# Self-attention: another order of turns, scores and the product with V inside a head, with the copies, maxima and exponentials reordered to match

### Which function is being tuned?

```python
def _attn(x, ctx, Wq, Wk, Wv, Wo, bo):
    b, n, _ = x.shape
    m = ctx.shape[1]
    q = (x @ Wq).reshape(b, n, HEADS, DHEAD)
    k = (ctx @ Wk).reshape(b, m, HEADS, DHEAD)
    v = (ctx @ Wv).reshape(b, m, HEADS, DHEAD)
    scale = DHEAD ** (-0.5)
    sim = jnp.einsum('bihd,bjhd->bhij', q, k) * scale
    attn = jax.nn.softmax(sim, axis=-1)
    out = jnp.einsum('bhij,bjhd->bihd', attn, v).reshape(b, n, INNER)
    return out @ Wo + bo
...
h = _ln(x, g1, be1)
x = _attn(h, h, Wq1, Wk1, Wv1, Wo1, bo1) + x
```

### What does the change do?

On PE, a head's work now runs in the order turn u=0, scores u=0, scores u=1, turn u=1, half product with V. On DVE the order becomes copy u=0, maximum u=0, reciprocal of the head before, maximum u=1, copy u=1, reciprocal u=0. On ACT it becomes copy u=0, exponentials u=0, copy u=1, exponentials u=1. Since the product of step g - 1 now ends an iteration, the results in lane v are taken at g = 3, 7, 11, 14 instead of 2, 6, 10, 14, and those in lane s at g = 5, 9, 13 instead of 4, 8, 12. No instruction is added or removed; the layer norm's slots stay as they are.

```diff
--- before.py
+++ after.py
@@ -289,7 +289,7 @@
 
 
     MEAN_HEAD, VARIANCE_HEAD, BIAS_HEADS = 3, 9, (11, 13)
-    KEYS_AHEAD, KEYS_HEAD, VALUES_AT = 4, H0 - 2, (0, 1)
+    KEYS_AHEAD, KEYS_HEAD, VALUES_AT, V_TAKES = 4, H0 - 2, (0, 1), {3: 0, 7: 2, 11: 4, 14: 6}
     V_BEGIN, S_BEGIN = 1 + KEYS_AHEAD // 2, 1 + KEYS_AHEAD // 2
     V_SHARE, S_SHARE = 12 + PAIRS // 2 + 1 + 2, 12 + PAIRS // 2 + 1
     v_done = lambda b: b * V_SHARE + (V_BEGIN + 12 - KEYS_AHEAD // 2 + (MEAN_HEAD + 1) // 4 + 1)
@@ -370,28 +370,36 @@
                         mm.then_inc(full, 1)
                         c.add()
 
+                def turn(g, u):
+                    e.wait_ge(p_ready, b * (H0 * UNITS) + (g * UNITS + u + 1))
+                    for j in range(2):
+                        e.wait_ge((tv_free, ts_free)[j], b * (2 * H0) + (2 * g + u))
+                        for kt in range(4):
+                            mm = e.transpose(core.banks[:, 4 + j, kt * P:(kt + 1) * P],
+                                             probs[:, 2 * (g % 2) + u, j, kt * P:(kt + 1) * P], core.ident[:])
+                        mm.then_inc(t_full, 1)
+
+                def scores(h, u):
+                    t = 2 * (h % 2) + u
+                    if h > 0:
+                        e.wait_ge(exp_done, b * (H0 * UNITS) + ((h - 1) * UNITS + (u + 1)))
+                    for j in range(2):
+                        r = DH0 * j
+                        mm = e.matmul(core.banks[:, 2 * u + j, :], q[r:r + DH0, h // 2, t * P:(t + 1) * P],
+                                      k_[r:r + DH0, h // 2, :], start=True, stop=True)
+                    mm.then_inc(s_full, 1)
+
                 for h in range(H0 + LAG):
                     g = h - LAG
-                    for u in range(UNITS):
-                        if g >= 0:
-                            e.wait_ge(p_ready, b * (H0 * UNITS) + (g * UNITS + u + 1))
-                            for j in range(2):
-                                e.wait_ge((tv_free, ts_free)[j], b * (2 * H0) + (2 * g + u))
-                                for kt in range(4):
-                                    mm = e.transpose(core.banks[:, 4 + j, kt * P:(kt + 1) * P],
-                                                     probs[:, 2 * (g % 2) + u, j, kt * P:(kt + 1) * P], core.ident[:])
-                                mm.then_inc(t_full, 1)
-                        if h < H0:
-                            t = 2 * (h % 2) + u
-                            if h > 0:
-                                e.wait_ge(exp_done, b * (H0 * UNITS) + ((h - 1) * UNITS + (u + 1)))
-                            for j in range(2):
-                                r = DH0 * j
-                                mm = e.matmul(core.banks[:, 2 * u + j, :], q[r:r + DH0, h // 2, t * P:(t + 1) * P],
-                                              k_[r:r + DH0, h // 2, :], start=True, stop=True)
-                            mm.then_inc(s_full, 1)
-                        if u == 0 and g >= 1:
-                            mix(g - 1)
+                    if g >= 0:
+                        turn(g, 0)
+                    if h < H0:
+                        scores(h, 0)
+                        scores(h, 1)
+                    if g >= 0:
+                        turn(g, 1)
+                    if g >= 1:
+                        mix(g - 1)
                     if h in VALUES_AT:
                         for t in range(2):
                             project_values(2 * VALUES_AT.index(h) + t)
@@ -438,32 +446,44 @@
                     V.add()
                 for m in range(KEYS_AHEAD, 8, 2):
                     take_key(m)
+                def take_turned(g, u):
+                    t = 2 * (g % 2) + u
+                    e.wait_ge(t_full, b * (4 * H0) + (4 * g + 2 * u + 1))
+                    e.tensor_copy(probsT[:, 0, :, t * P:(t + 1) * P],
+                                  core.banks[:, 4, :].rearrange("p (k q) -> p k q", k=4)).then_inc(tv_free, 1)
+
+                def maximum(h, u):
+                    e.wait_ge(s_full, b * (H0 * UNITS) + (h * UNITS + u + 1))
+                    e.tensor_reduce(nmax[:, 2 * (h % 2) + u, :], core.banks[:, 2 * u:2 * u + 2, :], AX.X, ALU.max,
+                                    negate=True).then_inc(nmax_ready, 1)
+
+                def reciprocal(h, u):
+                    slot = 2 * (h % 2) + u
+                    e.wait_ge(exp_done, b * (H0 * UNITS) + (h * UNITS + u + 1))
+                    e.reciprocal(rsum[:, slot, :], sums[:, slot, :]).then_inc(rsum_ready, 1)
+
                 for h in range(H0 + LAG):
                     g = h - LAG
-                    for u in range(UNITS):
-                        if g >= 0:
-                            t = 2 * (g % 2) + u
-                            e.wait_ge(t_full, b * (4 * H0) + (4 * g + 2 * u + 1))
-                            e.tensor_copy(probsT[:, 0, :, t * P:(t + 1) * P],
-                                          core.banks[:, 4, :].rearrange("p (k q) -> p k q", k=4)).then_inc(tv_free, 1)
-                        if h < H0:
-                            n = b * (H0 * UNITS) + (h * UNITS + u)
-                            e.wait_ge(s_full, n + 1)
-                            e.tensor_reduce(nmax[:, 2 * (h % 2) + u, :], core.banks[:, 2 * u:2 * u + 2, :], AX.X, ALU.max,
-                                            negate=True).then_inc(nmax_ready, 1)
-                        m = h * UNITS + u - 1
-                        if 0 <= m < H0 * UNITS:
-                            slot = m % (2 * UNITS)
-                            e.wait_ge(exp_done, b * (H0 * UNITS) + (m + 1))
-                            e.reciprocal(rsum[:, slot, :], sums[:, slot, :]).then_inc(rsum_ready, 1)
+                    if g >= 0:
+                        take_turned(g, 0)
+                    if h < H0:
+                        maximum(h, 0)
+                    if 0 < h <= H0:
+                        reciprocal(h - 1, 1)
+                    if h < H0:
+                        maximum(h, 1)
+                    if g >= 0:
+                        take_turned(g, 1)
+                    if h < H0:
+                        reciprocal(h, 0)
                     if h in VALUES_AT:
                         for t in range(2 * VALUES_AT.index(h), 2 * VALUES_AT.index(h) + 2):
                             e.wait_ge(ln.v_full, V(1))
                             e.tensor_copy(v_[:, t, 0:512], core.lane_v).then_inc(ln.v_free, 1)
                             V.add()
-                    if g >= 0 and g % 4 == 2:
+                    if g in V_TAKES:
                         e.wait_ge(ln.v_full, V(1))
-                        e.tensor_copy(q[:, g // 2 - 1, :], core.lane_v).then_inc(ln.v_free, 1)
+                        e.tensor_copy(q[:, V_TAKES[g], :], core.lane_v).then_inc(ln.v_free, 1)
                         V.add()
                     if more and g == KEYS_HEAD:
                         for m in range(0, KEYS_AHEAD, 2):
@@ -514,31 +534,38 @@
                     S.add()
                 for m in range(KEYS_AHEAD + 1, 8, 2):
                     take_key(m)
+                def take_turned(g, u):
+                    t = 2 * (g % 2) + u
+                    e.wait_ge(t_full, b * (4 * H0) + (4 * g + 2 * u + 2))
+                    e.activation(probsT[:, 1, :, t * P:(t + 1) * P],
+                                 core.banks[:, 5, :].rearrange("p (k q) -> p k q", k=4), ACT.Copy).then_inc(ts_free, 1)
+
+                def exponential(h, u):
+                    slot = 2 * (h % 2) + u
+                    e.wait_ge(nmax_ready, b * (H0 * UNITS) + (h * UNITS + u + 1))
+                    for j in range(2):
+                        last = e.activation(probs[:, slot, j, :], core.banks[:, 2 * u + j, :], ACT.Exp,
+                                            bias=nmax[:, slot, j:j + 1],
+                                            accum_out=sums[:, slot, j:j + 1])
+                    last.then_inc(exp_done, 1)
+
                 for h in range(H0 + LAG):
                     g = h - LAG
                     if g >= 0:
-                        for u in range(UNITS):
-                            t = 2 * (g % 2) + u
-                            e.wait_ge(t_full, b * (4 * H0) + (4 * g + 2 * u + 2))
-                            e.activation(probsT[:, 1, :, t * P:(t + 1) * P],
-                                         core.banks[:, 5, :].rearrange("p (k q) -> p k q", k=4), ACT.Copy).then_inc(ts_free, 1)
+                        take_turned(g, 0)
                     if h < H0:
-                        for u in range(UNITS):
-                            n = b * (H0 * UNITS) + (h * UNITS + u)
-                            slot = 2 * (h % 2) + u
-                            e.wait_ge(nmax_ready, n + 1)
-                            for j in range(2):
-                                last = e.activation(probs[:, slot, j, :], core.banks[:, 2 * u + j, :], ACT.Exp,
```

(12 more changed lines are left out.)

### Where does the old version spend its time?

The page is one execution under the profiler, slowest core; times in us unless marked ns, Lnnn a source line. Parts: engine busy times, 40 slices in busy tenths (PEclk is TensorE's granted clock), DMA queues, the critical chain, the costliest instruction groups (busy, mean ns, idle before and its releaser), DMA issues. The chain is left out here.

```text
span 6992.4 us, 73350 instructions
## 1 busy us (share of the span) xinstructions
PE 6159.2 (88%) x20442; PEld 2556.0 (37%) x20442; DVE 5108.7 (73%) x5941; ACT 3730.3 (53%) x6841; POOL 4728.1 (68%) x2199
## 2 busy tenths in 40 slices
PE   9999999988998888888888888888888888888898
PEld 4444444543443333222333222333223333323344
DVE  4444444543224999999999999999999999995623
ACT  4444444422224666666666666666666666664432
POOL 3333333222104999999999999999999999993300
PEclk9999999999999999898989998989899999989998
DMA  2000000211102323242323233333333232332000
GB/s 72 0 0 0 0 0 0 81 21 54 65 0 52 85 61 85 61 105 61 91 61 86 67 95 72 79 74 74 80 88 82 67 82 64 85 77 55 4 0 24
DMA packets 228459, 386.82 MB, mean 55 GB/s; under 512 B 46257, under 2 KB 64369, under 8 KB 225697
## 3 DMA queue, kind: packets, MB, share of 16 engines
q1 hardware_dynamic: 228128, 383.10, 22.5%
HBM read 206.48 MB, written 23.40 MB: 33 GB/s over the span
## 5 line engine op out<-in xcount | busy, mean ns | idle before, releaser
L2491 POOL TENSOR_TENSOR work<-work,weights 128x1024 f32<-128x1024 f32 x1152 | 2691.8, 2361 | 20.2 <-DMA weights<-mamba_bc 13.0
L2350 PE MATMUL banks<-work 128*64 128x512 f32 x4608 | 1368.0, 676 | 606.3 <-POOL work L2496 592.6
L2413 DVE TENSOR_TENSOR_SCAN banks<-banks,work 128x512 f32<-128x512 f32 x1296 | 1616.7, 1270 | 64.2 <-ACT banks L2460 64.2
L2460 ACT ACTIVATE banks<-work 128x512 f32<-128x512 f32 x2304 | 1497.7, 680 | 67.3 <-DVE work L2191 43.1
L2413 DVE TENSOR_TENSOR_SCAN work<-banks,work 128x512 f32<-128x512 f32 x1008 | 1264.2, 1269 | 102.1 <-ACT banks L2460 77.8
L2496 POOL TENSOR_TENSOR work<-work,weights 128x1024 f32<-128x1024 f32 x504 | 1187.7, 2357 | 91.3 <-ACT work L2083 91.3
L1923 PE MATMUL banks<-work,weights 128*128 128x512 f32 (+31 forms) x3796 | 1164.9, 458 | 3.0 <-DVE work L2164 3.0
L570 POOL TENSOR_TENSOR work<-work 128x1024 f32<-128x1024 f32 x256 | 484.0, 1893 | 803.6 <-DVE work L458 803.6
L1923 PEld LDWEIGHTS banks<-work,weights 128*128 128x128 f32 x3796 | 644.2, 192 | 621.8 <-issue 544.9
L2209 DVE TENSOR_TENSOR work<-banks,weights 128x512 f32<-128x512 f32 x1296 | 852.4, 669 | 0.0
L2350 PEld LDWEIGHTS banks<-work 128*64 128x64 f32 x4608 | 266.7, 144 | 1470.8 <-POOL work L2496 890.1
(11 more groups left out here) (309 smaller groups left out, 7288.7 us busy)
## 6 DMA issues: line engine op xcount, KB each, us to landing
weights<-mamba_bc SPq DMA_DIRECT2D x592, 256.0 KB, 5.0
work<-work SPq DMA_DIRECT2D x1160, 128.0 KB, 2.3
weights<-mamba_taps SPq DMA_DIRECT2D x5, 2048.0 KB, 7.4
weights<-cross_vo SPq DMA_DIRECT2D x16, 512.0 KB, 6.8
mamba_taps<-work SPq DMA_DIRECT2D x4, 2048.0 KB, 7.3
cross_vo<-weights SPq DMA_DIRECT2D x6, 1024.0 KB, 8.7
work<-in_conv_rows SPq DMA_DIRECT2D x16, 256.0 KB, 6.6
out_T<-X SPq DMA_DIRECT2D x8, 512.0 KB, 3.3
```

The costliest lines, as they stand in the source:

```text
L2350: mm = e.matmul(ybank[k % 2][64 * h:64 * h + 64, :], fold, ring_pair(n, j)[:, h, :], start=False, stop=(a == SP_ - 1))
L2413: e.tensor_tensor_scan(ub if by_pool(j) else da, da, ub, state[:, i:i + 1], ALU.mult, ALU.add).then_inc(scanned, 1)
L2460: e.activation(banks[:, slot_of(i), :], dt_rep[:, k % 2, h, :], ACT.Exp, scale=decay[:, f:f + 1]).then_inc(da_full, 1)
L2491: e.tensor_tensor(ring_pair(n, j), u_rep[:, k % 2], bc[:, a, 0, :].unsqueeze(1).to_broadcast([P, 2, TC]), ALU.mult) \
```

### How fast was the old version?

| | before |
|---|---|
| measured time | 6994.41 us |
| time of the profiled execution | 6994.55 us |
| its span | 6992.4 us |
| PE busy, whole span | 88% |
| a score matmul group for one unit (L390, x4) | 1.13 us busy |
| maximum of one unit (L452) | 1222 ns |
| DVE copy of a half turn (L447) | 683 ns |
| ACT copy of a half turn (L523) | 596 ns |
| one exponential (L531), four to a head | 684 ns |
| one scaling on POOL (L570), two to a head | 1893 ns |

### What was predicted before the run?

TensorE was taken as the limit, busy 387.8 of 400 us where the change acts. Terms -23.5 - 8.4 + 5.3 + 11.6 - 1 = -16 us gave 6978 us, range 6968 to 6991.

### Did it help?

About level: a run takes 0.16% less time than it did.

The kernel with the change takes 6985.24 us against 6995.42 us before (medians of 20 runs each, measured side by side): a ratio of 0.9984, 95% interval 0.9977 to 0.9991. That is 10.2 us less: clear of the spread between runs, but 0.16%, so it stays short of the edge of 0.2% from which the forecast counted a kernel as faster. The profiled execution has a span of 6983.0 us against 6992.4.

What follows compares the result with a forecast made beforehand.

Steps and rivals of the forecast that it cites:

- 0.21 us a head, 112 times: Scores back to back on TensorE in 14 iterations of 8 batches: 0.21 us off each, 23.5 us gained.
- the product that waited 1.20 us for the layer norm's scaling: Product with V, moved behind the second turn, should wait no more: 8.4 us gained over 7 batches.
- the layer norm's variance to wait about 1.65 us for lane s: At g = 9, lane s taken by a 0.59 us copy behind the second exponentials: 11.6 us lost in all.
- the layer norm's mean to wait 0.75 us for lane v: At g = 3, lane v emptied by a 0.67 us copy at the iteration's end: 7 waits, 5.3 us lost.
- VectorE's time table: In a head, second maximum ends near 4.9 us and second copy near 5.6 of 5.84 us.
- the end of a batch to gain a little: At the batch's end, costs and gains about balance, perhaps 1 us gained.
- two gains: In self-attention on TensorE: scores back to back, 23.5 us, and the product's wait for the scaling gone, 8.4 us.
- largest cost: In the layer norm's slot at g = 9, TensorE's variance waits about 1.65 us for lane s: 11.6 us.
- The fear that the chain of maxima and copies would not fit the shorter head: Each turn waits for its bank: head 6.25 us instead of 6.05, kernel 7025 us; chance of slower 0.09.

### Why the kernel became 10 us faster, and why the forecast of 16 was too high

The main cause: the two score groups of a head (one iteration h of the inner loop) now run side by side on TensorE, which is the engine that limits self-attention. A head fell from 6.05 to 5.84 us, in 14 iterations of 8 batches, about 23.5 us; waits that the new order brought, and others that it took away, brought the whole to 10. That it is the neighbourhood of the scores and not the place of the product was shown by two runs. With the product moved alone and the scores left apart, heads stayed at 6.05 us, and that kernel took 7004.04 us, 10.6 us more than before. With the scores together and the product directly behind them, the pair still took 1.91 us and the product 1.88, as after the change; that kernel was slower (7049.16 us) for another reason, a wait between its turns. The cost lies at the changes between the scores' matmuls on 64 rows and work on all 128. Weight loads on TensorE around the scores (L390 before, L388 after) of the kernel before, then of the kernel after (idle before them in brackets):

```profile
621.92 0.30 PEld L390 LDWEIGHTS banks<-work 64*128 64x128 f32 x4 [0.17 <-issue]
622.98 0.85 PEld L381 LDWEIGHTS banks<-ident,work 128*128 128x128 f32 x8 [0.76 <-POOL work L570]
```

```profile
626.78 0.30 PEld L388 LDWEIGHTS banks<-work 64*128 64x128 f32 x4 [0.17 <-ACT work L547]
627.32 0.19 PEld L388 LDWEIGHTS banks<-work 64*128 64x128 f32 x2 [0.24 <-issue]
627.75 0.19 PEld L388 LDWEIGHTS banks<-work 64*128 64x128 f32 x2 [0.23 <-issue]
628.70 0.86 PEld L378 LDWEIGHTS banks<-ident,work 128*128 128x128 f32 x8 [0.76 <-issue]
```

Inside the scores the next weights load after gaps of about 0.24 us; behind the last of them the turn's first weights come 0.76 us later. It is not GpSimd that they wait for, though the profile names it in the kernel before: its scaling had ended at 622.42, and in the kernel after the gap is the same with no releaser. Before, a head had that gap twice, now once; two score groups take 1.92 us together and 2.12 apart. The Trainium skill, TensorEngine Tiling (Array Packing), section Tiling Modes, says that changing the tiling mode drains TensorE. The trace agrees, with five changes of shape in a head before and four after, and 0.2 us between the two. A drain itself is seen in no row; what the rows show is that the gap goes with the change of shape, in either direction. In the kernel before, scores behind a projection on 128 rows (L335) have the gap, and so has the projection behind the scores; a turn (L381) behind that projection, 128 rows behind 128 rows, does not:

```profile
545.44 0.30 PEld L390 LDWEIGHTS banks<-work 64*128 64x128 f32 x4 [0.76 <-issue]
547.36 0.30 PEld L335 LDWEIGHTS banks<-weights,work 128*128 128x128 f32 x2 [0.76 <-issue]
...
553.90 0.14 PEld L381 LDWEIGHTS banks<-ident,work 128*128 128x128 f32 x1 [0.24 <-issue]
```

Behind a turn or a product the gap is shorter (0.17 and 0.39 us), so the price is not read from the gaps but from the timelines: 0.2 us. The products with V point the same way. At the end of a batch after the change two of them stand side by side, and are busy 3.67 us where two apart span 1.88 + 1.95 = 3.83:

```profile
652.74 3.67 PE L367 MATMUL banks<-work 128*64 128x256 f32 x32
```

Point by point, against the forecast of 6978 us (16 us less):

- The forecast took 0.21 us a head, 112 times, from two score groups that already stood side by side at the start of a batch (1.99 us busy instead of twice 1.13). Right: 0.21 us.
- It expected the product that waited 1.20 us for the layer norm's scaling to wait no more. Right: h=13 fell from 7.32 to 5.84 us, 8.9 us over 7 batches beyond the shorter head.
- It expected the layer norm's variance to wait about 1.65 us for lane s, the bank that ScalarE empties and whose take now stands behind the exponentials. Nearly right: the slot grew by 1.50 us, 10.5 us in all. With the take put ahead of the head's first copy and nothing else changed, the wait was gone and the kernel took 6969.71 us, ratio 0.9965 (0.9951 to 0.998).
- It expected the layer norm's mean to wait 0.75 us for lane v, the bank that VectorE empties at the end of a head. Too much: it waited 0.20. The error is in VectorE's time table: the forecast had the second maximum end near 4.9 us into the head and the second copy near 5.6, and they ended at 4.62 and 5.21. So the take of lane v ended at 5.87, just behind the 5.84 at which TensorE was ready. Worth 4 us in the kernel's favour.
- It put nothing for the start of a batch, where h=2 has no product with V yet. Its second turn (the transposes of one tile's probabilities) and the first turn of h=3 stand side by side, nothing hides the copies of the banks, and the turn waits 1.33 us, 8 times: 10.6 us, the largest miss and the step that failed. In a kernel with the product ahead of the second turn everywhere, every head had such neighbours, took 6.33 us, and the kernel 7049.16. Copying bank 4 ahead of the maximum in h=2 alone brought the wait on that bank from 1.33 to 0.44 us, but the half in bank 5 then waited 0.34 us on ScalarE, and a batch gained only 0.24 us; an order of h=2 that avoids both was not tried.
- It expected the end of a batch to gain a little (1 us in all). In the seven batches with a layer norm it lost 0.41 us each, about 2.9 us: the take of lane v waits for a product that now stands last in its iteration, and a late take of lane s holds ScalarE's copies back. The last batch gained about 0.5.
- It missed a gain: before, in the head behind the layer norm's squares, half a turn waited for ScalarE. That head fell from 6.53 to 5.84 us, 3.4 us over 7 batches beyond the shorter head.

Added up: -23.5 - 8.9 - 3.4 + 10.5 + 1.3 + 10.6 + 2.4 is -11 us; the trace has 10.45 at the end of self-attention, with 0.4 lost before the first scores, and the times have 10.2. The forecast's two gains and its largest cost were about right; what it lacked is a wait of 1.33 us at each batch's start, which steady heads do not show. That the total came within 6 us is partly luck: what it missed against the kernel (10.6 us, and 3.4 at the batches' ends) was mostly offset by what it missed in its favour (4 us at the mean, 3.4 behind the squares, 1.1 at the variance, 0.5 at the product that waited). It gave a gain beyond 0.2% a chance of 0.55; the gain measured is 0.16%. The fear that the chain of maxima and copies would not fit the shorter head did not come true: steady heads show no wait at 5.84 us.

### What carries over to other kernels?

On an engine that limits, count the changes of matmul shape in a loop and put groups of like shape side by side; price one by comparing two groups together with two apart, which a trace often has at the loop's edge. When work moves to the end of an iteration, look at every reader of what it produces and at each iteration where that work is missing: here the first heads and the layer norm's slots gave back more than half of the gain. A take that frees a bank belongs where its engine idles, not behind the longest work of the iteration: one line moved was worth 2.0 us a batch.

### What did the runs show of the hardware?

The same matmuls on the same data cost TensorE a different time by their neighbours alone: two score groups apart 2.12 us, together 1.92, at a granted clock of 1.00 in the stretch of 500 to 900 us before and after. Two products with V apart span 3.83 us, together 3.67. Behind a group of 512 columns the next weights load 0.76 us after its last ones where the shape changes, and 0.24 us after them where it does not. A turn (1.02) and a product (1.88) cost the same behind scores as behind each other. A single wait shown on TensorE can also stand for two: bank 4's copy was the last to end at h=3 (1.33 us), and with it out of the way bank 5's took over (0.34 us).
